# ScalarE instead of VectorE weights the gathered rows in the first attention pass

## What was changed

In the first pass (`split`), VectorE's multiply of a quad (128x512) is replaced by 16 activations on ScalarE (`a_weight`), one per tile and head, each of 128x32 with a column of the exponentials as its scale. `rows_used`, which lets GpSimd refill slots, is now raised by ScalarE. VectorE keeps the build of `s_mat`, TensorE waits for both, and the order of ScalarE's steps becomes: weight quad j+1, lookup chunk j, and in step 6 instead of 5 (for groups with a further one to look up) the exponential of the next group. The second attention pass is as before.

```diff
--- before.py
+++ after.py
@@ -1393,9 +1393,28 @@
                     nc.scalar.copy(scale[:, b:b + 1], sc_ps).then_inc(c["group_ready"], 1)
 
 
+                def a_weight(act, q, b, j):
+
+                    G = grp_of(q, b)
+                    if j == 0:
+                        act.wait_ge(c["group_ready"], 1 + G + 1)
+                        for k in range(GT // BT):
+                            rows_there(act, n, q, b * (GT // BT) + k)
+                    act.wait_ge(multiplied, n * NQ + SLOT_QUADS - 1 + G * NC + j)
+                    for k in range(QT):
+                        tile = b * GT + j * QT + k
+                        for h in range(H):
+                            last = nc.scalar.activation(weighted[:, j % 2, k, h * C:(h + 1) * C],
+                                                        rows[:, tile, h * C:(h + 1) * C], ACT.Copy,
+                                                        scale=e_e[:, b, j * QT + k, h:h + 1])
+                    last.then_inc(c["rows_used"], 1)
+
                 def v_make(dve, q, b, j):
 
                     G = grp_of(q, b)
+                    if split:
+                        build_s(dve, n, G * NC + j, j % 2).then_inc(s_ready, 1)
+                        return
                     if j == 0:
                         dve.wait_ge(c["group_ready"], 1 + G + 1)
                     dve.wait_ge(multiplied, n * NQ + SLOT_QUADS - 1 + G * NC + j)
@@ -1417,6 +1436,7 @@
 
                         dve.wait_ge(added, n * NT + 2 * QT + G * GT)
                         if split:
+                            dve.wait_ge(c["group_ready"], 1 + G + 1)
                             at = den[:, bass.ds(first, 1)]
                             nc.vector.tensor_scalar(at, at, scale_h[:, b:b + 1], None, ALU.mult)
                         at = acc[:, bass.ds(first, 1)]
@@ -1449,6 +1469,8 @@
 
                 def p_quad(pe, q, b, j):
                     G = grp_of(q, b)
+                    if split:
+                        pe.wait_ge(c["rows_used"], SLOT_QUADS + G * NC + j + 1)
                     pe.wait_ge(s_ready, n * NQ + G * NC + j + 1)
                     pe.wait_ge(added, n * NT + (G * NC + j + 1) * QT)
                     for k in range(QT):
@@ -1498,13 +1520,17 @@
                         if j - late in P_STEPS and nxt is not None:
                             P_STEPS[j - late](pe, *nxt)
 
-                def scalar_group(act, nxt, far):
+                def scalar_group(act, this, nxt, far):
                     for j in range(NC):
+                        if split and j + 1 < NC:
+                            a_weight(act, *this, j + 1)
                         if far is not None:
                             a_chunk(act, *far, j)
-                        if j == EXP_AT:
+                        if j == (EXP_AT if far is not None or not split else EXP_AT + 1) and nxt is not None:
                             a_exp(act, *nxt)
                             a_out(act, *nxt)
+                        if split and j == NC - 1 and nxt is not None:
+                            a_weight(act, *nxt, 0)
 
                 def run_groups(engine, group):
 
@@ -1534,6 +1560,8 @@
 
                     @block.scalar
                     def _(act):
+                        if split:
+                            act.sem_inc(c["rows_used"], SLOT_QUADS)
                         act.sem_inc(c["dist_ready"], 1)
                         act.sem_inc(c["st_ready"], 1)
                         act.sem_inc(c["exp_ready"], 1)
@@ -1543,10 +1571,14 @@
                                 a_chunk(act, 0, b, k)
                         a_exp(act, 0, 0)
                         a_out(act, 0, 0)
+                        if split:
+                            a_weight(act, 0, 0, 0)
                         with act.Fori(0, ROUNDS - 1) as q:
-                            scalar_group(act, (q, 1), (q + 1, 0))
-                            scalar_group(act, (q + 1, 0), (q + 1, 1))
-                        scalar_group(act, (ROUNDS - 1, 1), None)
+                            scalar_group(act, (q, 0), (q, 1), (q + 1, 0))
+                            scalar_group(act, (q, 1), (q + 1, 0), (q + 1, 1))
+                        scalar_group(act, (ROUNDS - 1, 0), (ROUNDS - 1, 1), None)
+                        if split:
+                            scalar_group(act, (ROUNDS - 1, 1), None, None)
 
                     @block.tensor
                     def _(pe):
@@ -1568,7 +1600,8 @@
                     @block.vector
                     def _(dve):
                         credits(n, None, dve)
-                        dve.sem_inc(c["rows_used"], SLOT_QUADS)
+                        if not split:
+                            dve.sem_inc(c["rows_used"], SLOT_QUADS)
                         dve.sem_inc(c["dtm_used"], 2)
                         dve.sem_inc(c["ad_used"], 1)
                         dve.sem_inc(c["diff_ready"], 1)
```

## The computation

```python
h = (x @ W).reshape(N, H, C)                      # H = 4, C = 32
e = leaky_relu(a_src[src] + a_dst[dst], 0.2)      # edges x H
m = segment_max(e, dst)
expe = exp(e - m[dst])
denom = segment_sum(expe, dst)
out = segment_sum(h[src] * (expe / denom[dst])[:, :, None], dst)
```

## Baseline

| | |
|---|---|
| median time of 3 runs | 5838.95 us |
| the profiled execution's own time | 5830.51 us |
| its span in the profile | 5828.7 us |
| busy over the span: PE, DVE, ACT, POOL | 50%, 50%, 14%, 69% |
| busy from 600 to 900 us, in the first pass: PE, DVE, ACT, POOL | 200.29, 231.28, 79.73, 231.03 us |
| granted clock of TensorE from 600 to 900 us | 0.77 |
| idle of VectorE ahead of the sum `z`, for gathered rows, from 500 to 1000 us | 75.0 us in 12 waits |

### Its profile

The page is one execution under the profiler, slowest core; times in us unless marked ns, Lnnn a source line. Parts: engine busy times, 40 slices in busy tenths (PEclk is TensorE's granted clock), DMA queues, the critical chain, the costliest instruction groups (busy, mean ns, idle before and its releaser), DMA issues. The chain is left out here.

```text
span 5828.7 us, 75056 instructions
## 1 busy us (share of the span) xinstructions
PE 2892.7 (50%) x15242; PEld 2341.8 (40%) x15243; DVE 2937.9 (50%) x10441; ACT 817.8 (14%) x1684; POOL 4020.1 (69%) x4170
## 2 busy tenths in 40 slices
PE   4666666676333333743333335333333545555556
PEld 2444454443333333433333334333333434444445
DVE  4777777764333333433333335333333546666666
ACT  3222222222000000210000002000000322222220
POOL 3777777703777777567777775777777577777771
PEclk7777777788555555865555558555555655555655
DMA  3222222223222222522222222222222211111111
GB/s 92 55 54 54 54 53 54 53 71 140 54 53 54 53 54 53 190 77 53 53 53 53 53 53 82 53 53 53 53 53 53 52 30 30 29 30 29 30 30 33
DMA packets 266669, 332.15 MB, mean 57 GB/s; under 512 B 155082, under 2 KB 184906, under 8 KB 266378
## 3 DMA queue, kind: packets, MB, share of 16 engines
q0 software_dynamic: 133120, 249.04, 18.2%
q1 hardware_dynamic: 133274, 80.63, 4.6%
HBM read 259.44 MB, written 67.79 MB: 56 GB/s over the span
## 5 line engine op out<-in xcount | busy, mean ns | idle before, releaser
L617 POOL DMA_INDIRECT rows<-tab_rel,idx_slot x1664 | 1570.0, 943 | 779.3 <-issue 776.5
L617 POOL DMA_INDIRECT rows<-tab_gat,idx_slot x1664 | 1657.0, 996 | 620.6 <-issue 573.2
L723 PE MATMUL ps<-s_mat,rows 128*128 128x128 f32 x4992 | 1150.3, 422 | 1872.7 <-DMA rows<-tab_rel,idx_slot 1202.4
L723 PEld LDWEIGHTS ps<-s_mat,rows 128*128 128x128 f32 x4992 | 1065.1, 323 | 1961.9 <-issue 1890.6
L737 DVE TENSOR_TENSOR acc<-acc,ps 128x128 f32 x2496 | 720.2, 289 | 1889.7 <-PE ps L723 1605.9
L617 POOL DMA_INDIRECT rows<-tab_typ,idx_slot x832 | 785.0, 944 | 298.5 <-issue 297.9
L1455 PE MATMUL ps<-s_mat,g_weighted 128*128 128x128 f32 x3328 | 708.7, 379 | 243.5 <-DVE s_mat L637 194.4
L1455 PEld LDWEIGHTS ps<-s_mat,g_weighted 128*128 128x128 f32 x3328 | 611.6, 275 | 322.8 <-issue 224.0
L1428 DVE TENSOR_TENSOR acc<-acc,ps 128x128 f32 x1664 | 476.0, 286 | 124.2 <-PE ps L1459 20.7
L1373 ACT ACTIVATE g_dist<-ps,neg_p 128x512 f32<-128x512 f32 x416 | 286.0, 687 | 1467.1 <-PE ps L1318 1434.7
L730 DVE TENSOR_TENSOR s_mat<-ps,dst_rel 128x512 f32<-128x512 f32 x624 | 424.3, 684 | 86.2 <-issue 57.5
(11 more groups left out here) (186 smaller groups left out, 2342.3 us busy)
## 6 DMA issues: line engine op xcount, KB each, us to landing
rows<-tab_gat,idx_slot POOLq DMA_INDIRECT x1664
rows<-tab_rel,idx_slot POOLq DMA_INDIRECT x1664
tab_rel<-p_stage SPq DMA_DIRECT2D x50, 512.0 KB
tab_rel<-s_stage SPq DMA_DIRECT2D x50, 512.0 KB, 3.1
rows<-tab_typ,idx_slot POOLq DMA_INDIRECT x832
tab_typ<-s_stage SPq DMA_DIRECT2D x12, 512.0 KB, 2.9
g_dtm_i<-in_dst_row SPq DMA_DIRECT2D x52, 65.0 KB, 2.2
idx_slot<-idx_src SPq DMA_DIRECT2D x208, 4.0 KB, 1.7
```

The costliest lines, as they stand in the source:

```text
L617: nc.gpsimd.indirect_dma_start(out=rows[:, j, 0:width], out_offset=None, in_=table[:, :], in_offset=bass.IndirectOffsetOnAxis(ap=idx_slot[ ...
L723: last = nc.tensor.matmul(ps[:, j % 2, k * P:(k + 1) * P], rows[:, j * QT + k, 0:D], s_mat[:, j % 2, k, :], start=True, stop=True)
```

## A guess before measuring

ScalarE was to bound the first pass: 32 us of activations and some 12.6 us, given as 44.8, 45.3 with waits, against GpSimd's 42.1. 3.2 us x 26 groups = 83 us; 5839 + 83 gives 5922 us, range 5805 to 6080.

## Measured

Change in run time: +0.29%.

The changed kernel takes 5855.35 us (median of 7 runs, 5854.48 to 5856.67), the kernel before 5839.0 us in the same comparison (7 runs, 5832.83 to 5840.15): ratio 1.0029, 95% interval 1.002 to 1.0039. That is 16 us slower. The time lies inside the forecast range, but the forecast loss was 83 us, five times as large.

What follows compares the result with a forecast made beforehand.

Steps and rivals of the forecast that it cites:

- the forecast loss: First pass: ScalarE over GpSimd's bound by 3.2 us in each of 26 groups, 83 us added to 5839 us.
- 0.07 us per gather: First-pass gathers on GpSimd: excess from starting with VectorE's multiply; if all left, a group is 2.2 us shorter.
- the relief of the gathers: First pass: gathers freed of VectorE's multiply, 2.2 us a group at most, expected to be hidden behind ScalarE.
- ScalarE's 45.3 us per group: First pass: 32 us of new activations and some 12.6 us of existing items, given as 44.8, 45.3 with small waits.
- GpSimd's 42.1 us: First pass before the change: 32 gathers of 1.316 us per group, taken as the pace.
- 0.25 us each: ScalarE, first pass: assumed cost of each new 128x32 activation back to back, 128 per group, 32 us.
- the overlap: ScalarE activations back to back: 482 ns overlap down to 413, so 305 ns alone becomes some 235 to 260 ns.
- The other work of ScalarE: First pass: 0.69 + 0.63 us per quad; per group 0.30 us of exponential and about 0.6 us of small copies.
- The waits, put at 1.5 us: ScalarE per group: about 1 us waiting for TensorE, plus small waits taking 44.8 to 45.3 us.
- 12.6 us: ScalarE's existing items per group in the first pass, including a wait of about 1 us for TensorE.
- under 220 ns per activation: Rival: at 220 ns or less ScalarE stays under 41 us a group, GpSimd bounds, about 5800 us; faster 0.24.

## Looking back

### Why the prediction had the direction right and the size wrong

**The main cause.** The changed kernel is slower because ScalarE, with 16 small activations per quad, and TensorE now form a loop that takes 42.67 us per group of 32 tiles, where GpSimd's gathers had set 42.17 us before. The loop can be shortened at one place: ScalarE weights the next group's first quad only behind its last lookup chunk, while TensorE waits 5.0 us for that quad and then starts on it at half clock. With those two steps of ScalarE swapped and nothing else changed, a group took 40.37 us and the kernel 5792.09 us against 5828.9 us before, where the change as made is at 1.0029 of the time before. Two activations fewer per quad in the old order did the same: 40.40 us a group and 5786.64 us. From the first group's sum `z` to the last one's the change costs 15.5 us in the traces, against 16 us measured; the two traces also differ by 6.7 us in stages where the kernels are the same, so this agreement is no closer than a few us.

**Right: GpSimd set the pace before, and VectorE's multiply was not on the path itself.** Before, GpSimd waited 2.4 us in 500 us, and VectorE waited 75 us for rows.

**Right: the multiply slowed the gathers.** The estimate was 0.07 us per gather. With one activation per quad and no multiply on VectorE gathers took 957 ns, and with the multiply alone put back 1016 ns; the kernel went from 5778.81 to 5826.24 us with it. In the trace before, a gather that began with a multiply took 1.58 us, which is the usual 0.94 us plus nearly the whole 0.67 us of the multiply. By the Trainium skill, "SBUF — State Buffer", section "SBUF: two separate sides", VectorE and GpSimd share one pair of ports under an exclusive lock, and of a GpSimd instruction that reads SBUF and a VectorE instruction with two inputs there, whichever comes second "fully blocks". The 1.58 us agree, but the rule as it stands does not cover all that the trace before shows:

```profile
728.97 0.67 DVE L1405 TENSOR_TENSOR g_weighted<-rows,g_e_e 128x512 f32<-128x512 f32 x1
729.03 1.91 POOL L617 DMA_INDIRECT rows<-tab_gat,idx_slot  x1 [0.31 <-issue]
```

This gather, and seven more of the pass, took 1.9 us, more than gather and multiply one after the other (1.61 us). And 115 of the 208 multiplies began while a gather had been under way for 0.15 us or more; none of them took over 0.69 us, and these gathers averaged 957 ns. What a multiply holds up is a gather that begins with it or behind it; no run shows why.

The forecast said that the relief of the gathers would be hidden behind ScalarE, and it was: the gathers gained 35 us over the pass, and GpSimd's waits for rows to be released rose from 6 to 46 us.

**Right in part: ScalarE takes over as the bound.** One activation per quad in place of 16 (all four tiles scaled by one column of exponentials) gave 5778.81 us, two more than 16 per quad 5899.27 us, against 5827.5 us before. But ScalarE bounds only together with its waits: two more activations added 3.5 us of work a group and only 2.1 us of time.

**Wrong: ScalarE's 45.3 us per group, and so the loss of 83 us.** This is the step that failed. The forecast added up what ScalarE does in a group, 45.3 us, and took 3.2 us more than GpSimd's 42.1 us for each of 26 groups; a group took 42.67 us. The terms: 128 activations were put at 0.25 us each, 32 us. They take 3.48 us per 16 back to back, 0.217 us each, 27.8 us: 4.2 us too much. The forecast took 305 ns as what one costs alone, which the trace shows to the nanosecond, but took the overlap from 128x128 activations with two operands from SBUF, 69 ns; here it is 88 ns. The other work of ScalarE was put at 11.6 us and takes 10.1 us (444.34 us busy in 500 us is 37.9 us a group, less 27.8 us), since its spans overlap too. The waits, put at 1.5 us, are 4.8 us, the rest of the 42.67. The forecast's terms also do not add up as written: 32 and 12.6 us are 44.6, not 44.8, so its 45.3 should have been 45.1. As the kernel's loss is the small difference of two numbers near 42, an error of 2.6 us in one of them made 83 us of 16.

The Trainium skill, "VectorE: DVE Perf Modes", section "The TRN2 errata — SBUF-src ops pay a fixed extra latency per instruction", gives ScalarE 224 cycles and one per element from SBUF to SBUF, at 1.2 GHz. By it a 128x32 activation is estimated at (224 + 32) / 1.2 = 213 ns, where the trace has 217 ns back to back. The record of one alone, 305 ns, is not what such an activation costs in a row of them.

**The direction was right partly by luck.** The forecast said that under 220 ns per activation GpSimd would stay the bound and the kernel take some 5800 us. The activations did come under 220 ns: with 27.8 us for them in its own sum, a group costs ScalarE under 41 us, and the forecast would have been faster, not slower. The kernel still came out slower because of what the forecast had put at 1.5 us, the waits: two errors, one each way. With the order of two steps changed, and most of the wait ahead of the chunks gone, the kernel did end on the other side: 5792.09 us against 5828.9 us before.

**A second guess that fell.** The trace of the changed kernel shows the last group's rows taken up 14.9 us behind the last gather, against 4.0 us, which looks like a loss in the drain of the pass. With 15 of the last 16 quads weighted on VectorE again the kernel took 1.0027 of the time before, no better than the change, so the drain mostly shows the lag that the pass has already built up.

Left open: whether the slow clock behind TensorE's 5 us gap or the gap itself costs more of the loop. No run separates them.

### What to carry to other kernels

When work moves to an idle engine, add up a whole period of that engine, waits for its partners included, and price small instructions by a back-to-back run of them, not by the mean of one. If the sum comes close to the present bound, look at the order of the engine's steps first: what another engine waits for goes ahead of what nobody waits for. And read the pace from something done once per period, not from an engine that runs ahead into buffers.

### What the runs showed that was not expected

- In a row of 128x32 activations each has a record of 305 ns but adds only 217 ns; a busy time divided by the count says what it costs, the mean does not.
- A multiply with two inputs in SBUF, 0.68 us once per quad, stretched GpSimd's gathers by 59 ns on average (957 to 1016 ns), 47 us over 832 gathers. The builds of the 0/1 matrices, four to a quad and longer in sum (0.86 us), were there in both kernels, and with them alone the gathers averaged 957 ns, 13 ns over the 944 ns of the usual one. A multiply lengthened gathers that began with it or up to half a microsecond after it, and no multiply that began with a gather well under way took over 0.69 us.
- ScalarE can be 93% busy without setting the pace, and at 89% busy set it: the difference was the order of two of its steps.
